# An order table for a four-stage attention kernel: half slots, late score banks, and first queries stacked in two parts

### What does this kernel compute?

```python
def _L1_conv_ref(inputs, Wa, Wo, gamma):        # one head, 32 channels
    w = jnp.einsum('oi,bihw->bohw', Wa, inputs)  # query, key, value
    s = jnp.einsum('bcn,bcm->bnm', query, key_)
    attn = jax.nn.softmax(s, axis=2)
    y = jnp.einsum('bcm,bnm->bcn', value, attn)
    return jnp.einsum('oi,bihw->bohw', Wo, y) * gamma[0] + inputs

def _L2_conv_ref(x, ...):                        # 8 heads of 32 channels
    h = _group_norm(x, gn_weight, gn_bias)
    qkv = jnp.einsum('bchw,oc->bohw', h, qkv_weight) + qkv_bias
    attn = softmax(jnp.einsum('bncd,bncf->bndf', q, k) * hd ** (-0.5))
    out = jnp.einsum('bndf,bncf->bncd', attn, v)
    return x + jnp.einsum('bchw,oc->bohw', out, proj_weight) + proj_bias

def _L3_conv_ref(x, ...):                        # as stage 2, but adds to the normed image
    xn = group_norm(x, gamma, beta)
    ...
    return out + xn

x = _L0_conv_ref(x, ...); x = _L1_conv_ref(x, ...); x = _L2_conv_ref(x, ...); x = _L3_conv_ref(x, ...)
```

### What does the change do?

Seven things change. (1) The model that ordered the events of stages 1 to 3 is gone; a string per stage lists them, one letter for each event. (2) Which engine sums each tile of keys is set anew, now for each stage by itself. (3) A step of 256 queries takes half a slot, so that ten of them fit where five did. (4) In the last two groups of stages 2 and 3 the scores rotate over five banks, the two new ones being the second banks of the two pairs that the maxima use. (5) The first 512 queries are stacked in two parts of 256, and the first group waits for the first part alone. (6) The matmuls on constants ahead of the first maxima go from 16 to 2 per stage, those between norm and projection from 13 to 11. (7) After the power on GpSimd the gain and the bias of a norm are worked out on VectorE instead of GpSimd.

```diff
+HALF = SLOT // 2
...
-BANKS = {"max_a": 0, "max_b": 2, "score_a": 4, "score_b": 5, "score_c": 6, "values": 7}
+BANKS = {"max_a": 0, "max_b": 2, "score_a": 4, "score_b": 5, "score_c": 6, "values": 7, "score_d": 1, "score_e": 3}
 SCORES = ["score_a", "score_b", "score_c"]
 RINGS = {"max": ["max_a", "max_b"], "score": SCORES, "values": ["values"], "work": ["values"] + SCORES,
-         "spare": ["values", "max_a", "max_b"] + SCORES}
+         "spare": ["values", "max_a", "max_b"] + SCORES, "late": SCORES + ["score_d", "score_e"]}
+LATE = 4
...
+def halves_of(layer, g):
+
+    return 2 if layer == 1 or GROUPS[layer][g][2] == QW else 1
+
+
+def slot_plan(steps):
+
+    at, olds, user, n = {}, {}, {}, 0
+    for step in steps:
+        units = [(n + i) % (2 * PROB_SLOTS) for i in range(halves_of(*step[:2]))]
+        n += len(units)
+        at[step] = units[0]
+        olds[step] = list(dict.fromkeys(user[u] for u in units if u in user))
+        user.update((u, step) for u in units)
+    return at, olds
...
-WARM = {"norm": 6, "apply": 13, "softmax": 10, "stacks": 16}
+WARM = {"norm": 6, "apply": 11, "softmax": 10, "stacks": 2}
 FILL = {("turn", 0): 12, ("mix", 0): 1}
 
 
-SUMMERS = {1: [["pool"] * 3 + ["dve"] * 5] * 4,
-           2: [["pool"] * 6 + ["pe"] * 2] +
-              [["pool"] * 5 + ["pe"] * 3] +
-              [["pool"] * 7 + ["pe"] * 1] +
-              [["pool"] * 3 + ["dve"] * 5] * 2 + [["pool"] * 3 + ["dve"] * 4 + ["pe"] * 1]}
-SUMMERS[3] = SUMMERS[2]
+SUMMERS = {1: [["pool", "dve", "dve", "dve", "dve", "pool", "dve", "dve"],
+               ["pool", "pool", "pool", "dve", "pool", "dve", "pool", "dve"],
+               ["pool", "pool", "dve", "dve", "dve", "dve", "pool", "dve"],
+               ["pool", "pool", "pool", "dve", "dve", "dve", "dve", "pool"]],
+           2: [["pool", "pool", "pool", "pool", "pool", "pool", "pe", "pool"],
+               ["pool", "pe", "pe", "pool", "pool", "pe", "pool", "pool"],
+               ["pool", "pool", "pool", "pool", "pool", "pool", "pool", "pe"],
+               ["pool", "pool", "dve", "pool", "dve", "dve", "pool", "dve"],
+               ["pool", "dve", "dve", "pe", "dve", "pool", "pool", "dve"],
+               ["pool", "dve", "pe", "pe", "dve", "pool", "pe", "dve"]],
+           3: [["pool", "pool", "pool", "pool", "pool", "pool", "pe", "pool"],
+               ["pool", "pe", "pe", "pool", "pool", "pool", "pool", "pe"],
+               ["pool", "pool", "pool", "pool", "pool", "pool", "pe", "pool"],
+               ["pool", "pool", "pool", "dve", "dve", "dve", "dve", "dve"],
+               ["dve", "pe", "pool", "pe", "dve", "pe", "pool", "dve"],
+               ["dve", "dve", "pool", "dve", "pool", "pe", "dve", "dve"]]}
...
+    if e[0] == "score" and e[1] > 1 and e[2] >= LATE:
+        return [("late", e)]
...
-HOLDS = {
...
-EAGER = {1: {"add": 0.72, "direct": 2.16, "direct_lo": 1.23, "evacuate": 1.23, "finish": 0.48, "invert": 1.09, "max": 1.24,
...
+LETTERS = {"d": "direct", "e": "direct_lo", "q": "qk", "h": "hi", "l": "lo", "k": "stack", "v": "v", "m": "max", "r": "maxrow",
+           "s": "score", "p": "values", "a": "sum", "b": "sum", "f": "finish", "c": "evacuate", "i": "invert", "g": "scale",
+           "o": "out", "t": "add", "u": "stats", "w": "store"}
+ORDER = {
+    1: ("dddedeeevmmvmmrmsssmrsbmsabsmpbbssrbfacspasaasbbcsfrigbiotssbosputgabosocuabfpaatticugoabbbtuufiogot"
+         "outtuu"),
...
+    2: ("qhqhlqqhlqkqlhhlkqqlhlkmhmlvmmvmkhmvlmmvmrkmsmsskksmsmsspmsmapappsmssasmaasrmsmskpmpsmssmspassmmsssp"
...
+    3: ("qhqqhqhlhllqkqhkkllqhlkqhkmkmvlmmhvmmlvmmvmrmskmsssmsmksssmsasampssmsamsaspparmsmsppssmmsppmssasmpcm"
...
+def events_of(layer):
...
-    waiting = list(after)
-    while waiting:
-        can = [(could_start(e), n) for n, e in enumerate(waiting) if all(b in ended for b in after[e])]
-        time, n = min(can, key=lambda c: (c[0] - EAGER[layer].get(waiting[c[1]][0], 0.0), c[1]))
-        assert time < NEVER
-        e = waiting.pop(n)
-        plan.append(e)
-        for ring, key in opens(e):
-            user[RINGS[ring][turns[ring] % len(RINGS[ring])]] = key
-            turns[ring] += 1
-        for n, (engine, us) in enumerate(holds[e]):
-            if n:
-                time = max(time + HANDOVER, engine_free.get(engine, 0.0))
-            time += us
-            if engine not in ("dma", "lag"):
-                engine_free[engine] = time
-        ended[e] = time
-    return plan
+    events = {k: iter(v) for k, v in events_of(layer).items()}
+    return [next(events[k]) for k in ORDER[layer]]
...
+FIRST_QUERIES, FIRST_W = (0, 0), GROUPS[2][0][2]
+ORDERED = [x for x in PIECE_ORDER if x != "v"]
...
-            return prob[STEPS[layer, g, s] % PROB_SLOTS]
+            return prob[:, SLOT_AT[layer, g, s] * HALF:(SLOT_AT[layer, g, s] + halves_of(layer, g)) * HALF]
...
+                    if (m, i) == FIRST_QUERIES:
+                        pe.wait_ge(first_stacked, 16 * 3 * (layer - 1))
+                    if (m, i) != FIRST_QUERIES or q0 + w > FIRST_W:
+                        pe.wait_ge(stacked[a], STACKED[a][("stack", layer, m, i)])
...
-                        sp.dma_start(dst[r:SPLIT:3, HPT * t:HPT * (t + 1), chunk(i)].bitcast(F32),
-                                     src.bitcast(F32)).then_inc(stacked[a], 16)
+                        if (m, i) == FIRST_QUERIES:
+                            sp.dma_start(dst[r:SPLIT:3, HPT * t:HPT * (t + 1), 0:FIRST_W].bitcast(F32),
+                                         src[:, 0:FIRST_W].bitcast(F32)).then_inc(first_stacked, 16)
+                        else:
+                            sp.dma_start(dst[r:SPLIT:3, HPT * t:HPT * (t + 1), chunk(i)].bitcast(F32),
+                                         src.bitcast(F32)).then_inc(stacked[a], 16)
+                    if (m, i) == FIRST_QUERIES:
+                        for r in range(3):
+                            src = (lo if low_block(s, i) == head_rows(r) else hi)[a]
+                            sp.dma_start(dst[r:SPLIT:3, HPT * t:HPT * (t + 1), FIRST_W:QW].bitcast(F32),
+                                         src[:, FIRST_W:QW].bitcast(F32)).then_inc(stacked[a], 16)
...
-                    own(pool.tensor_tensor(rstd[:, :], gvar[:, :], half_power[:, :], ALU.pow))
-                    own(pool.tensor_tensor(ga[:, :], rstd[:, :], col(f"gn{layer}_scale"), ALU.mult))
-                    own(pool.tensor_tensor(shift[:, :], gm[:, :, 0], ga[:, :], ALU.mult))
-                    pool.tensor_tensor(gb[:, :], col(f"gn{layer}_bias"), shift[:, :], ALU.subtract).then_inc(affine_ready, 1)
+                    pool.wait_ge(gvar_ready, 3 * NORMS[("norm", layer)])
+                    pool.tensor_tensor(rstd[:, :], gvar[:, :], half_power[:, :], ALU.pow).then_inc(rstd_ready, 1)
...
-                    before = STACKED[a].before(e)
-                    if before:
-                        act.wait_ge(stacked[a], before)
+                    earlier = STACKED[a][("stack", layer, m, i)] - 16 * 3
+                    if earlier:
+                        act.wait_ge(stacked[a], earlier)
+                    if a == home(*FIRST_QUERIES) and (layer == 3 or ORDERED.index((m, i)) > ORDERED.index(FIRST_QUERIES)):
+                        n = layer - 1 if ORDERED.index((m, i)) > ORDERED.index(FIRST_QUERIES) else layer - 2
+                        act.wait_ge(first_stacked, 16 * 3 * n)
...
-                        n = STEPS[layer, g, s] - PROB_SLOTS
-                        if n >= 0:
-                            old = ("values",) + STEP_LIST[n]
-                            act.wait_ge(prob_used, VALUES[old])
-                            for x in last_sums(*old[1:]):
+                        for old in SLOT_USERS[layer, g, s]:
+                            act.wait_ge(prob_used, VALUES[("values",) + old])
+                            for x in last_sums(*old):
...
+                elif what == "power":
+
+                    dve.wait_ge(const_loaded, 32)
+                    layer, done = e[1], (1 + T) * NORMS[("norm", e[1])]
+                    dve.wait_ge(*taken(("mean", layer)))
+                    dve.wait_ge(rstd_ready, NORMS[("norm", layer)])
+                    dve.tensor_tensor(ga[:, :], rstd[:, :], col(f"gn{layer}_scale"), ALU.mult).then_inc(affine_ready, 1)
+                    for t in range(T):
+                        dve.scalar_tensor_tensor(gb[:, t:t + 1], shift[:, t:t + 1], rstd[:, t:t + 1], col(f"gn{layer}_bias", t),
+                                                 ALU.mult, ALU.add).then_inc(affine_ready, 1)
...
+                    if layer == 3 and (g, qt, j) in ((0, 0, 0), (0, 0, 1)):
+                        beside = {"max_a": "score_d", "max_b": "score_e"}[USES.bank[e]]
+                        pe.wait_ge(*taken([key for key in USES.uses[beside] if key[1] == 2][-1]))
```

(62 more changed lines are left out.)

69 lines of the change are left out of this document (33 added, 36 removed).

### What did one profiled run look like?

The page is one execution under the profiler, slowest core; times in us unless marked ns, Lnnn a source line. Parts: engine busy times, 40 slices in busy tenths (PEclk is TensorE's granted clock), DMA queues, the critical chain, the costliest instruction groups (busy, mean ns, idle before and its releaser), DMA issues.

```text
span 414.0 us, 6302 instructions; the slowest of 8 cores (409.7 to 414.0 us)
## 1 busy us (share of the span) xinstructions
PE 394.8 (95%) x2471; PEld 221.6 (54%) x2476; DVE 291.8 (70%) x345; ACT 198.9 (48%) x364; POOL 176.5 (43%) x82
## 2 busy tenths in 40 slices
PE   7999899889999999999999999999999999999996
PEld 3764678534775555454334554477554555433454
DVE  4223666843588879887988773269888988797974
ACT  2211343022257528766675603216652967576650
POOL 1124112210009553994927601001954499491760
PEclk9999999998899999999999999889999999999999
DMA  4830000009960000000000002995000000000002
GB/s 122 232 119 2 0 2 2 0 31 222 221 136 2 2 1 2 0 2 1 0 2 2 2 0 60 217 221 112 2 2 0 2 0 2 0 0 2 2 27 76
DMA packets 11164, 18.90 MB, mean 46 GB/s; under 512 B 1280, under 2 KB 3456, under 8 KB 11136
## 3 DMA queue, kind: packets, MB, share of 16 engines
q1 hardware_dynamic: 10704, 18.29, 19.0%
q10 hardware_dynamic: 432, 0.21, 0.4%
HBM read 4.87 MB, written 1.05 MB: 14 GB/s over the span
## 4 chain that ended last, share of the span: by engine, by line
PE 76%; DVE 13%; POOL 4%; ACT 3%; issue 2%; DMA 2%; SPq 0%; DVEq 0%; ACTq 0%; POOLq 0%
PE psum L923 19%; PE psum L1083 17%; PE psum L1112 14%; PE psum L1129 10%; DVE acc_dve L552 9%; PE psum L1143 5%; PE psum L1126 3%; POOL acc_pool L552 3%; PE psum L1094 2%; PE psum L1078 2%; DMA image<-in_x 2%; PE psum L959 1%; ACT prob L734 1%; DVE stats L767 1%; DVE image L913 1%
## 5 line engine op out<-in xcount | busy, mean ns | idle before, releaser
L879 DVE TENSOR_REDUCE negmax<-psum 128x1 f32<-128x1024 f32 x136 | 161.3, 1219 | 40.1 <-PE psum L1083 39.8
L734 ACT ACTIVATE prob<-psum 128x512 f32<-128x512 f32 x272 | 146.2, 599 | 67.8 <-PE psum L1112 57.9
L1112 PE MATMUL psum<-Q,K 100*128 100x256 f32 (+1 forms) x416 | 104.2, 345 | 6.0 <-ACT prob L734 3.9
L552 POOL TENSOR_TENSOR acc_pool<-prob 128x1024 f32<-128x1024 f32 (+2 forms) x16 | 40.8, 2550 | 160.7 <-ACT prob L734 98.0
L552 POOL TENSOR_TENSOR acc_pool<-acc_pool,prob 128x1024 f32<-128x1024 f32 (+2 forms) x34 | 103.8, 3054 | 4.9
L1112 PEld LDWEIGHTS psum<-Q,K 100*128 100x128 f32 x416 | 65.7, 188 | 63.9 <-issue 45.4
L1083 PE MATMUL psum<-K,Q 96*128 96x512 f32 x272 | 93.6, 429 | 0.0
L1129 PE MATMUL psum<-prob,vT 128*32 128x256 f32 (+1 forms) x768 | 74.8, 461 | 0.0
L1083 PEld LDWEIGHTS psum<-K,Q 96*128 96x128 f32 x272 | 45.7, 191 | 22.0 <-issue 11.5
L552 DVE TENSOR_TENSOR acc_dve<-acc_dve,prob 128x256 f32<-128x256 f32 (+2 forms) x28 | 42.3, 1509 | 3.0 <-ACT prob L734 0.3
L923 PE MATMUL psum<-normed,wqkv_sb 128*128 128x512 f32 x64 | 30.2, 628 | 0.6 <-ACT normed L655 0.6
(11 more groups left out here) (132 smaller groups left out, 303.5 us busy)
## 6 DMA issues: line engine op xcount, KB each, us to landing
K<-hi SPq DMA_DIRECT2D x12, 256.0 KB, 5.0
Q<-wqk_sb SPq DMA_DIRECT2D x12, 256.0 KB, 8.9
K<-lo SPq DMA_DIRECT2D x6, 256.0 KB, 5.7
Q<-products SPq DMA_DIRECT2D x6, 256.0 KB, 8.6
K<-products SPq DMA_DIRECT2D x6, 256.0 KB, 11.5
image<-in_x SPq DMA_DIRECT2D x4, 256.0 KB, 6.5
Q<-hi SPq DMA_DIRECT2D x4, 256.0 KB, 10.0
wqkv_sb<-in_wqkv2T SPq DMA_DIRECT2D x1, 768.0 KB, 8.6
```

Of the source, the lines that this page charges most:

```text
L552: engine.tensor_tensor(total, so_far, this, ALU.add).then_inc(summed[by], 1)
L734: act.activation(slot_of(layer, g, s)[:, at:at + width], bank(e)[:, 0:width], ACT.Exp, scale=1.0 if layer == 1 else SCALE).then_inc(taken( ...
L879: dve.tensor_reduce(negmax[group_number(e) % len(negmax)][:, at:at + 1], psum[:, two:two + 2, :].rearrange("p a n -> p (a n)"), AX_X, ALU. ...
L1112: ins = pe.matmul(bank(e)[:, a * w:(a + 1) * w], K[0:ROWS, h, kt * P:(kt + 1) * P], Q[0:ROWS, h, q0:q0 + w], start=True, stop=True)
```

### How fast was the old version?

| | us |
|---|---|
| median of 3 runs | 415.17 |
| lowest and highest | 414.89, 415.27 |
| the profiled execution | 415.78 |
| its span in the profile (slowest core) | 414.0 |

### Did it help?

Change in run time: -5.5%.

| | before | after |
|---|---|---|
| median, us | 415.06 (4 runs) | 392.17 (4 runs) |
| lowest and highest, us | 414.89, 415.27 | 392.08, 392.30 |
| span of the slowest core, us | 414.0 | 390.3 |

The ratio is 0.945, with a 95% interval from 0.9432 to 0.9469.

The account below looks back on a forecast made before the run. TensorE was taken to bound most of stages 2 and 3. Fills 7.4 us, late groups 4.6 us, norms 0.6 us and stage 1 0.6 us sum to 13.2 us, so 402.0 us, between 396.5 and 409.5 us.

Parts of the forecast that it names:

- That TensorE, busy all the time, has nothing more to give in the middle: Stages 2 and 3 before the late groups: TensorE is the bound, busy 16.08 of 16.20 us; no gain from order.
- The late groups: End of stages 2 and 3: half slots, five banks, more sums on TensorE give about 2.3 us a stage, 4.6 us.
- The fills: Ahead of the first maxima, TensorE loses 14 of 16 constant matmuls: 3.7 us in each of two stages, 7.4 us.
- way to the other side: Fixed order keeps engines waiting in turn, first maxima wait for K stacks: 417 us; chance of slower 0.04.
- Ahead of stage 2: Stage 1: new order and other adders give perhaps 0.6 us; the norm comes 0.2 us sooner.
- The norm's step after the variance: Gain and bias after the power, on VectorE instead of GpSimd: 0.2 us sooner, 0.6 us in three norms.

### Why was the prediction right in its direction and too small?

The kernel went from 415.06 to 392.17 us. The prediction had 402.0 us: faster, by 13.2 us in place of 22.9 us. Below, the "head" of stages 2 and 3 is the piece from the norm to the first row of maxima, the "middle" reaches from there to the evacuation of the fourth of six groups, and the "late" piece from there to the end of the stage. The prediction had about 1.0 us ahead of stage 2, 7.4 us for the two heads, nothing for the middles and 4.8 us for the late pieces. On a core that was among the slowest in both kernels the gains were 3.1, 6.5, 5.9 and 8.3 us.

**Main cause.** The table of events, together with the adders that it was made for, carries the gain. With the order and adders of before put back and everything else of the change kept (half slots, five late banks, 2 fills, split stack, shorter norm), the kernel took 410.56 us beside 410.94 us of the kernel before on the same chip, a ratio of 0.9985 where the whole change has 0.945. The other parts are worth something only to this table. Each alone, in the table's presence: 14 fills a stage put back cost 1.6%, three banks in place of five 1.3%, the old adders 4.2% (ratios to the kernel before on each run's own chip).

**That TensorE, busy all the time, has nothing more to give in the middle: this step failed.** The prediction took TensorE for the bound of the whole stage up to the late groups, on a stretch beside the last projections in which it was busy for 16.08 of 16.20 us, and put the gain of a new order there at nothing. That piece went from 96.64 to 93.96 us in stage 2, with the same 610 matmuls on record, and from 96.66 to 93.48 us in stage 3, with 622 in place of 610. The busy time itself fell, from 94.86 to 92.85 us in stage 2 and from 94.90 to 92.93 us in stage 3. TensorE pays for each change of width, that is between values, which it multiplies on tiles of 32 of its columns, and scores or maxima, which take all 128: one set of values matmuls between maxima took 0.57 us, five sets in a row 2.29 us, so 0.43 us a set and 0.14 us for the change ahead of it; a pair of maxima took 0.66 us behind values and 0.47 us behind scores, 0.19 us for the change back. The table has 58 such changes in that piece of stage 2 and 56 in that of stage 3, in place of 71. At 0.165 us each, 13 and 15 changes make 2.1 of the 2.7 us and 2.5 of the 3.2 us. TensorE's idle time there fell as well, by 0.7 and 1.2 us; which waits went was not traced.

Two runs bear the price out, one from each side. The new order with its values set apart and the same work had 10 changes more in that piece of stage 2 and 14 in stage 3 and took 1.65 and 2.48 us more, 0.17 and 0.18 us each; over the middle and late pieces of both stages 40 changes more took 6.6 us. The old order with its values in pairs had 18 less in that piece and took 1.85 us less, 0.10 us each; TensorE's idle time grew by 0.3 us of it, and why the rest is missing was not separated. Values are also fp32 where scores and maxima are fp32r, but a projection, fp32 on all 128 columns, was charged 0.10 us ahead of values and nothing behind scores, so it is the width that costs. The Trainium skill, TensorEngine Tiling (Array Packing), section Tiling Modes, says that a change of tiling mode (not only of tile) drains TensorE. The trace agrees in that such a change costs 0.14 to 0.19 us; that it is the drain that costs it, no run here separates.

**The late groups: the wait was named, the size was about half, and the order was left out.** The prediction summed 2.3 us a stage for slots, banks and adders, near the modelled idle time of TensorE (2.2 and 1.9 us). Measured were 4.1 and 4.4 us. The parts that it named give little with the old order: with slots, banks and all the rest of the change but the order and the adders, the late piece of stage 2 took 34.27 us in place of 35.05 us, and that of stage 3 33.0 us as before, on the mean of the cores. Two things are on top of the idle time. TensorE's own busy time there fell, from 32.87 to 30.27 us in stage 2, though it took over sums (294 matmuls in place of 275): the changes of width went from 25 to 14, which makes 1.8 us at 0.165 us each; the rest of it was not separated. And VectorE was busy for 25.48 us of the old late piece and for 18.02 us of the new one, GpSimd for 16.29 and 11.99 us. Neither half of the change does it alone: the new order with the old adders took 42.95 us for this piece (30.95 us with the new ones), in part at half the granted clock, and the old order with the new late adders 37.00 us (34.27 us with the old ones). Fewer changes alone do not help here either: with its values in pairs the old order's TensorE work fell by 2.0 us in this piece and the piece grew by 0.7 us, as its chain runs through sums on VectorE (10.8 us) and GpSimd (5.6 us). Five banks are worth 2.65 us of it in stage 2: with three the piece took 33.60 us.

**The fills: near in size, with a condition that was missed.** The prediction took 3.7 us a stage for 14 matmuls on constants that go. At like clock (granted 0.91 and 0.90) the head shrank by 3.2 us in each of stages 2 and 3, and at full clock the 14 put back made it 3.0 us longer, 30.33 in place of 27.31 us, with nothing caught up behind it. So the term was 0.5 to 0.7 us a stage too large: it comes to 0.26 us a fill, from a stretch with a granted clock of 0.81, and at full clock a fill cost 0.22 us. With the old order and its 14 fills gone the head of stage 2 took 29.5 to 30.3 us at full clock, against 31.27 us at 0.96, of which about 0.8 us is the clock by estimate (the kernel after took 28.12 us at 0.97 and 27.31 us at 1.00). So there the same 14 gave 0.1 to 1 us: the low part of the eighth projection, whose buffer a transfer held until 106.24 us, stood ahead of most first maxima on VectorE, and most of the fills' time turned into idle time, up to 2.9 us. This is what the prediction named as a way to the other side (first maxima that wait for transfers), and the new table is what avoids it.

**Ahead of stage 2: undersized.** The prediction had 0.6 us for stage 1 and 0.2 us for each norm. On the mean of the eight cores the norm of stage 2 came 2.3 us sooner (84.13 in place of 86.40 us). The norm's step after the variance was right: it gives 0.27 us on the slowest cores (from the power on GpSimd to the norm's first row: 85.67 to 87.23 us before, 82.92 to 84.21 us after). The rest is the order of stage 1. With the order and adders of before put back the mean start was 86.41 us, and with the old adders alone put back in the new order 83.88 us. Which wait of stage 1 the new order ends was not traced.

**The way to the other side** (417 us, engines that wait in turn in a fixed order made for other durations) did not come true for this table. A neighbour did get slower: with the new late adders in the old order the kernel was 0.9% slower than before. Whether its engines waited in turn was not traced.

### What carries over to other kernels?

A busy engine is not a bound on what its order can give: look at how the time of a like group of matmuls scales with the length of its run, and count the changes between full-width and tiled matmuls. An order, the engine that does each side task, and the depth of the buffers are one setting; tried singly on top of an old order, each can measure as nothing or as a loss. Putting tiled matmuls in a row paid where TensorE was busy for 98% of the time (1.85 us in a middle piece), and not in the late groups, where the piece grew by 0.7 us although TensorE's work shrank.

### What did the runs show of the hardware?

First, the fixed time of 0.14 to 0.19 us for each change between matmuls on 32 columns and on 128, above, and none between scores and maxima, nor between scores (fp32r) and a projection (fp32), both on 128 columns.

Second, sums on VectorE and GpSimd hold each other up. The kernel before in the late groups of stage 2 (timeline):

```profile
201.76 4.55 POOL L552 TENSOR_TENSOR acc_pool<-acc_pool,prob 128x2048 f32<-128x2048 f32 x1
202.57 5.90 DVE L552 TENSOR_TENSOR acc_dve<-prob 128x2048 f32<-128x2048 f32 x1
```

And the kernel after:

```profile
198.04 2.29 DVE L505 TENSOR_TENSOR acc_dve<-acc_dve,prob 128x2048 f32<-128x2048 f32 x1
199.09 5.70 POOL L505 TENSOR_TENSOR acc_pool<-acc_pool,prob 128x2048 f32<-128x2048 f32 x1 [3.30 <-ACT prob L687]
201.00 5.94 DVE L505 TENSOR_TENSOR acc_dve<-acc_dve,prob 128x2048 f32<-128x2048 f32 x1 [0.66 <-ACT prob L687]
```

A VectorE sum of 2048 elements took 2.29 us when it started ahead of a GpSimd sum, and 5.90 or 5.94 us when a GpSimd sum was already under way. The Trainium skill, SBUF — State Buffer, section SBUF: two separate sides, says that a VectorE operation with two SBUF inputs and a GpSimd operation that reads SBUF take a shared pair of ports in turn, each for its whole length. The trace agrees: 201.76 plus 4.55 is 206.31 us, 2.16 us before the VectorE sum's end at 208.47 us, about the length of one sum alone. GpSimd waits likewise: its sum that started 1.24 us before the end of VectorE's took 5.70 us, 1.15 us more than the 4.55 us above. All sums on VectorE together fell from 64.0 to 45.6 us between the two kernels; how much of that is less overlap and how much fewer tiles was not measured.

Third, TensorE's granted clock fell to half where it had been idle. The late piece of stage 2, new order with the old adders (columns as above, the clock third from the end):

```profile
215.90:218.30 2.40, 0.02 (x1) 0.02 (x1) 2.19 (x4) 2.17 (x5) 0.00 (x0) 1.00 0.00 0
218.50:221.90 3.40, 3.40 (x24) 2.32 (x16) 1.23 (x1) 0.92 (x2) 1.61 (x1) 0.50 0.00 0
```

A second idle stretch of 6.0 us, from 223.3 us on, was again followed by half the clock, and the whole piece has 0.84. The old order with values in pairs has 0.95 in that piece on six of its eight cores, after 2.1 us without a matmul. The two kernels themselves have 1.00 there.

Fourth, another loss of clock came without idle time. In the heads of stages 2 and 3 the slowest cores of both kernels had a granted clock of 0.81 for 15.1 us, from 97.1 to 112.2 us in the kernel before with TensorE busy for 15.01 us of it; core 4 of the kernel after had 1.00 throughout. So one kernel's head of stage 2 took 27.31 us on one core and 29.41 us on another, and heads can be compared only at like clock. What set it off no run here shows.
